# Queries of the attention stage loaded two steps ahead, in the middle of a step

## The diff under test

The load of the next step's queries goes from the front of the step into its middle. In step 0 the queries of step 1 are still loaded at the front. In every step up to the one before the last but one, after the second chunk's transfers, SyncE waits until both heads of step n + 1's queries are split, and then loads those of step n + 2 into `q_raw`. The condition `tail != 1` leaves out step 30, for which there is no step n + 2.

```diff
                 if not last:
                     if not first:
                         sp.wait_ge(s_full, n * 6)
                         load_k(n + 1, (b + 1) % 2)
-                    sp.wait_ge(q_ok, n * 2 + 2)
-                    load_q(p if b < B - 1 else p + 1, (b + 1) % B)
+                    if first:
+                        sp.wait_ge(q_ok, 2)
+                        load_q(0, 1)
...
                     if not (last and q >= 2):
                         sp.dma_start(ch_raw[:, s, :], ...).then_inc(ch_ld[s], 16)
+                    if q == 1 and not last and tail != 1:
+                        sp.wait_ge(q_ok, n * 2 + 4)
+                        load_q(p if b < B - 2 else p + 1, (b + 2) % B)
```

## The computation

```python
mod = (_silu(L0_c) @ L0_wmod).reshape(L0_c.shape[0], 6, 1, -1)
h = _layernorm(x) * (1 + ca) + sa
q = (h @ Wq + bq).reshape(b, 16, t, 128)          # b = 4, t = 512
k = (h @ Wk + bk) ...
v = (h @ Wv + bv) ...
logits = einsum('bhtd,bhds->bhts', q, k) * scale
weights = softmax(logits + mask)                   # causal
out = einsum('bhts,bhsd->bhtd', weights, v)
x = x + ga * (out.reshape(b, t, h * dh) @ Wo + bo)
h = _layernorm(x) * (1 + cb) + sb
x = x + gb * ffn(h)                                # 8 experts, top 2, and a shared one
```

## Baseline

| what | value |
|---|---|
| time of the profiled execution | 1688.79 us |
| its span | 1687.0 us |
| PE busy over the span | 1561.8 us (93%), granted clock 0.965 |
| DVE, ACT, POOL busy | 61%, 43%, 39% |
| DMA | 303.82 MB, mean 180 GB/s |
| loads of `q_raw` (L674) | 32, first issued at 353.9 us, last at 1082.8 us; median 7.2 us to landing |
| loads of `ch_raw`, `keys` to `k_even` | 2.8 us and 6.1 us to landing |
| GpSimd's split of one head of queries | 1105 ns (`q_hi`, L874) and 1562 ns (`q_lo`, L876) |

### One profiled run, no edit

How to read it: one execution, slowest core, us unless ns; L and a number is a source line. 1 busy time by engine, 2 the same in 40 slices (tenths; PEclk the granted TensorE clock), 3 DMA queues, 4 the chain that set the end, 5 groups by cost and what they waited for, 6 DMA issues and landing times.

```text
span 1687.0 us, 29744 instructions
## 1 busy us (share of the span) xinstructions
PE 1561.8 (93%) x8844; PEld 1382.3 (82%) x8845; DVE 1032.9 (61%) x2255; ACT 727.0 (43%) x1728; POOL 663.5 (39%) x713
## 2 busy tenths in 40 slices
PE   6899999988989999999999999778998899999997
PEld 3677778877988888889899888677898788888886
DVE  5866666756766767767767667577657322222257
ACT  3532223346655656556656556442231233232232
POOL 2113333544465544555555556675221211111043
PEclk9999999997999999999999999889999899999999
DMA  7336545576546465655556564678213354655555
GB/s 247 131 137 208 203 177 193 212 255 215 175 137 196 136 197 167 196 148 174 165 176 177 167 200 131 187 232 320 87 38 132 150 181 180 252 202 193 180 170 180
DMA packets 203199, 303.82 MB, mean 180 GB/s; under 512 B 80304, under 2 KB 142128, under 8 KB 195968
## 3 DMA queue, kind: packets, MB, share of 16 engines
q1 hardware_dynamic: 193136, 276.56, 49.0%
q0 software_dynamic: 5680, 18.62, 3.8%
q10 hardware_dynamic: 4320, 7.87, 1.5%
HBM read 187.35 MB, written 115.64 MB: 180 GB/s over the span
## 4 chain that ended last, share of the span: by engine, by line
PE 38%; DMA 25%; issue 10%; POOL 10%; SPq 8%; DVE 7%; ACT 1%; POOLq 1%; another core or an unknown queue 0%; DVEq 0%; ACTq 0%
PE bank L1378 19%; PE bank L1473 15%; DMA q_raw<-q_transposed 13%; DMA slot_results<-y_sb 5%; DMA ch_raw<-wexp 4%; POOL ch_lo L876 3%; POOL q_hi L874 3%; SPq L747 2%; SPq L746 2%; POOL ch_hi L874 2%; SPq L749 2%; PE bank L1391 1%; PE bank L1632 1%; PE bank L1658 1%; SPq L678 1%
## 5 line engine op out<-in xcount | busy, mean ns | idle before, releaser
L1378 PE MATMUL bank<-w,xt_hi 128*128 (+2 forms) x1136 | 286.7, 334 | 9.6 <-issue 4.3
L1378 PEld LDWEIGHTS bank<-w,xt_hi 128*128 128x128 f32 x1136 | 198.5, 191 | 22.1 <-issue 11.6
L874 POOL CAST q_hi<-q_raw 128x512 fp32r<-128x512 f32 x64 | 70.7, 1105 | 299.6 <-DMA q_raw<-q_transposed 299.6
L1378 PE MATMUL bank<-w,xt_lo 128*128 (+2 forms) x568 | 185.6, 327 | 0.0
L1215 ACT ACTIVATE prob<-prob,row_inv 128x128 f32<-128x128 f32 (+3 forms) x256 | 137.1, 560 | 101.0 <-DVE row_inv L2026 101.0
L1378 PE MATMUL bank<-wv_hi,h_hi 128*128 128x256 f32 x512 | 153.8, 300 | 22.4 <-POOL wv_lo L876 18.3
L2151 DVE TENSOR_TENSOR ht_lo<-bank,ht_hi 128x128 fp32r<-128x128 f32 (+1 forms) x213 | 48.4, 283 | 194.8 <-ACT ht_hi L1312 191.1
L1378 PE MATMUL bank<-w,ht_hi 128*128 (+3 forms) x426 | 143.4, 418 | 17.7 <-DVE ht_lo L2151 17.6
L1203 ACT ACTIVATE prob<-bank,neg_max 128x128 f32<-128x128 f32 (+3 forms) x256 | 133.9, 526 | 44.3 <-DVE neg_max L2018 43.9
L1378 PE MATMUL bank<-wv_lo,h_hi 128*128 128x256 f32 x512 | 149.9, 293 | 0.0
L1378 PE MATMUL bank<-wv_hi,h_lo 128*128 128x256 f32 x512 | 149.8, 293 | 0.0
(11 more groups left out here) (227 smaller groups left out, 4136.7 us busy)
## 6 DMA issues: line engine op xcount, KB each, us to landing
keys<-k_ring SPq DMA_DIRECT2D x64, 512.0 KB, 3.0
ch_raw<-wexp SPq DMA_DIRECT2D x128, 170.0 KB, 2.8
experts_hi<-ch_hi SPq DMA_DIRECT2D x128, 170.0 KB, 2.0
experts_lo<-ch_lo SPq DMA_DIRECT2D x128, 170.0 KB, 2.3
w<-experts_hi SPq DMA_DIRECT2D x10, 2176.0 KB, 8.7
w<-experts_lo SPq DMA_DIRECT2D x10, 2176.0 KB, 15.3
q_transposed<-q_out SPq DMA_DIRECT2D x64, 256.0 KB, 2.0
k_even<-keys SPq DMA_DIRECT2D x16, 1024.0 KB, 6.1
```

Of the source, the lines that this page charges most:

```text
L874: pool.tensor_copy(hi, raw).then_inc(split_hi, 1)
L1378: ins = pe.matmul(dst, a, m, start=(k == 0), stop=(k == last))
```

## Expected

The prediction took two nearly full loops, TensorE's and GpSimd's, to bound the attention, with TensorE's 42.4 us of gaps as the most to gain. Taking back 28 of 32.6 us of waits, 1685.4 - 28 = 1657; it predicted 1658 us, range 1646 to 1676.

## Measured

The kernel now needs 3.5% less time.

| | before | after |
|---|---|---|
| median | 1685.24 us (4 runs) | 1625.02 us (4 runs, 1623.09 to 1630.59) |
| ratio | | 0.965, 95% interval 0.962 to 0.968 |
| profiled execution, its span | 1688.79 us, 1687.0 us | 1623.74 us, 1621.9 us |
| granted clock over the span | 0.965 | 0.978 |

The change takes 60 us out, more than twice the forecast, and more than all the idle time that TensorE showed in the stretch read for it. The attention itself shortened from 740.5 to 679.0 us, which is nearly all of the 65 us between the two spans. Lines of the source behind the edit moved by four (L1378 is now L1382, L1538 is L1542, L874 is L878), those between its two parts by one (L749 is L750).

The account below looks back on a forecast made before the run.

Parts of the forecast that it names:

- The change takes the 7 us transfer out of GpSimd's loop: Attention, GpSimd's loop: the queries' transfer runs under the chunks of the step before; head 0 is split about 4 us into a step.
- The new wait of SyncE costs it nothing: SyncE in the attention: waiting for the split queries is free, as GpSimd splits head 1 before chunk 2 in any case.
- has some 9 us of slack: GpSimd in the attention: its own work is 12.5 us a step, leaving some 9 us even if queries slow chunk loads.
- TensorE has 42.4 us of gaps to give and no more: TensorE in the attention: busy 662.6 of 705 us; taking back all 42.4 us of gaps would give 1643 us.
- TensorE needs about 22.1 us of work a step: Attention: GpSimd's turns of 24.3 us with wv or wo splits overrun TensorE's 22.1 us step, those of 21.2 us do not.
- The sum: Of TensorE's 32.6 us of waits in the attention, 28 come back, the rest going to hidden ACT and DVE waits: 1657 us.
- 32.6 us of named waits: TensorE's waits for GpSimd's splits in the attention: wv_lo 18.3 us and q_lo 14.3 us; half of them would give 1669 us.
- A TensorE with fewer gaps may be granted less: Clock in the attention: 5% below 0.96 adds 35 us to TensorE's 662.6, about 1692 us; chance of slower 0.04.

## Looking back

### Why the prediction found the right mechanism and less than half of the gain

**The cause, as shown.** The kernel before ran at the pace of a loop outside TensorE: SyncE loaded the next queries, GpSimd waited for them, split them and four chunks of weights, and SyncE came to the next load only when the chunks were stored. From 400 to 1080 us GpSimd waited for transfers alone (285.6 us for queries, 16.6 us for chunks) and SyncE for GpSimd alone (427.9 us), neither for TensorE, and no piece of the chain of waits from 400 to 1030 us is TensorE's. With the wo and wv splits in two of four turns, a step took 22.89 us on average. TensorE's own work for a step, at full clock and without waits, takes 21.11 us, as the changed kernel shows for 570 us without a gap. Loading the queries in the middle of the step takes their transfer off this loop, and TensorE sets the pace: 24 x 1.78 = 42.7 us in steps 4 to 28, 61 us with the first and last steps; 98.6% of the chain from 400 to 1030 us is then TensorE's. Making the loop shorter in two other ways gave most of the gain too: the queries issued ahead of the keys took 1634.7 against 1674.0 us; the wo and wv splits cut to an eighth, with all transfers in place and GpSimd waiting for queries nearly as long as before (275.5 us), took 1631.6 against 1674.7 us. Adding 3.3 us of copies a step on GpSimd to the first of these brought it to 1689.3 us, and adding them to the changed kernel left it at 1636.3 us.

**"The change takes the 7 us transfer out of GpSimd's loop": right.** GpSimd's wait for the queries fell from 285.6 to 1.1 us, and TensorE's waits for wv_lo (18.3 us) and q_lo (14.3 us) are gone.

**"The new wait of SyncE costs it nothing", GpSimd "has some 9 us of slack": right in kind, a little high in size.** SyncE does wait (62.3 us in 30 waits from 400 to 1050 us), but for a split that comes before the next chunk anyway. In that stretch GpSimd waited for TensorE 214.4 us, about 7 us a step, and that is its slack. 3.3 us more of GpSimd's work each step cost 0.14 us a step; more than that was not tried. In sum that kernel was still 11 to 13 us slower than the change alone on two other chips, in part at the end of the attention, where GpSimd has work of the next stage.

**"TensorE has 42.4 us of gaps to give and no more", "TensorE needs about 22.1 us of work a step": this step failed.** It took busy time for work. A matmul at half clock is busy too, and during or just behind most of its waits of over 2 us TensorE was granted half clock: 3.5 us without work at 748.1 us, then 5.5 us at 0.50 (one wait of 2.8 us, at 697.3 us, had none behind it). Between 414 and 1080 us such stretches were 41 us long in the kernel before, and 0 us in the same steps after. In the whole attention the gaps fell by 39.0 us and the busy time by 22.5 us, for the same matmuls. So a step's work was 21.1 us and not 22.1; the 1.0 us between them is, as an estimate, the clock's (some 58 of the 705 us ran at half clock, which costs 29 us, over 30 steps). The sum took back 28 us of the 32.6 us of named waits and left the rest to waits for ScalarE and VectorE behind them, but in the middle of the attention no such waits came up: from 416 to 1025 us TensorE was never idle. Even all the 42.4 us of idle time lay 18 us short of the measured 60. The sound sum was that of two loops. Four turns of GpSimd's loop took 91.8 us (690.55 to 782.33 us, from one load of the queries to the fourth after it), and TensorE's step without a wait took 21.1 us in the kernel before already (542.26 to 563.37 us between two starts of `o_hi`), 84.4 us for four. The difference of 7.4 us, eight times for 32 steps, gives an estimate of 59 us.

**"A TensorE with fewer gaps may be granted less": wrong in sign.** The clock rose from 0.965 to 0.978 over the span, and in the middle of the attention from 0.97 to 1.00. Between 414 and 1080 us of the kernel before, each stretch at half clock began during or just behind idle time of TensorE; without idle time none came. The Trainium skill describes this in "TensorE: Matmul & The Clock Gate", "HAM oscillation — how this bites in real kernels": a wait for a transfer between batches of matmuls lets the clock drop, and the next batch starts cold. The trace agrees, here with a wait for a split (0.50 right behind the wait at 748.1 us).

**But the clock was not the cause.** It would be a mistake to book 39 us to gaps and 22 us to the clock as two gains. When matmuls without a use kept TensorE at work through its waits in the kernel before, the clock was full from 430 to 1030 us and the time stayed: 1672.4 against 1674.0 us, ratio 1.000 (0.9975 to 1.0024). That run alone is weak evidence, because the added matmuls were themselves 43 us of work and left some 13 us in which a cost of the clock could have shown. The waits decide it: from 400 to 1080 us of the kernel before GpSimd and SyncE never waited for TensorE, so its clock could not lengthen their loop. At half clock TensorE came later to a point at which it would have waited for GpSimd anyway. Gaps and slow stretches together filled the difference between two loops, and only the loops' lengths count.

The Trainium skill warns in "Perfetto Trace Analysis", "Identifying the Most-Contended Engine", that matmul busy time "is not a good measure of how close you are to roofline" on TensorE, for a reason of its own, that pipelined matmuls look smaller in a trace. This case bears out the warning for another reason, the clock: TensorE was busy for 93% of the attention before, and the attention became 8.3% shorter with the same matmuls.

**What stays open.** The queries ahead of the keys gave 0.7% less than the change, with each step 0.37 us longer and no wait of TensorE over 0.8 us but at the attention's end; ScalarE and VectorE hold 16% of the chain of waits from 400 to 1030 us there, and under 1% in the changed kernel. What makes them later was not tried. Nor was it found why the same kernel with 3.3 us of copies a step took 15 us more than the kernel before on its chip.

### What to carry to other kernels

Where one engine is 93% busy and waits now and then for a chain through other engines and transfers, do not bound the gain by its idle time. Look first whether the engines of that chain ever wait for the busy engine; if they do not, the chain sets the pace. Then compare its turn, averaged from one load to the next, with the busy engine's time for the same work in a stretch where its clock is full and nothing waits; the difference times the number of steps is an estimate of the gain. Here 3.3 us of work a step on GpSimd cost 0.14 us a step where its turn fitted into TensorE's step, and some 1.4 us a step (21.48 to 22.89) where it did not.

### What the runs showed of the hardware

- A wait of TensorE for 3.5 us (748.1 to 751.6 us) was followed by 5.5 us at granted clock 0.50, and these count as busy.
- Over the same matmuls (4045 and 4047 records), 41 us at half clock made TensorE's busy time 20.8 us longer (630.0 against 609.2 us).
- The same 512 KB of queries landed in a median of 7.2 us when issued 0.6 us behind 1 MB of keys, in 4.5 us when issued ahead of them, and in 3.7 us in the middle of a step. With the queries ahead, the 1 MB of keys took 7.6 to 7.8 us instead of 6.0 to 6.1.
- The kernel before, paced by a loop through transfers, took 1685.2, 1674.0 and 1674.7 us on three chips, and the changed kernel, paced by TensorE in the attention, 1625.0 and 1623.0 us on two of them; the cause was not tried.
